# Two feed-forward products spread over four macro steps, and a reordered setup, in a three-layer graph attention kernel

**Profile.** The page is one execution under the profiler, slowest core; times in us unless marked ns, Lnnn a source line. Parts: engine busy times, 40 slices in busy tenths (PEclk is TensorE's granted clock), DMA queues, the critical chain, the costliest instruction groups (busy, mean ns, idle before and its releaser), DMA issues. The chain is left out here.

```text
span 6672.3 us, 133172 instructions
## 1 busy us (share of the span) xinstructions
PE 5200.3 (78%) x31689; PEld 3849.0 (58%) x31689; DVE 4348.2 (65%) x11815; ACT 4155.3 (62%) x8236; POOL 4769.5 (71%) x5032
## 2 busy tenths in 40 slices
PE   5677777777777578888878878768888888888887
PEld 4555555555555456555555555545666666666665
DVE  3566666666666466676666666656666777676665
ACT  3555555555555466666666666646666766666675
POOL 2777777777777577777777777757777777777773
PEclk8788888888888788887888888877888888888888
DMA  8555555555555455555555555545555555555453
GB/s 175 146 151 148 147 147 151 147 148 151 148 150 149 115 152 161 152 158 159 157 160 157 158 158 154 161 124 141 141 145 143 147 144 142 144 143 146 138 149 83
DMA packets 514259, 982.41 MB, mean 147 GB/s; under 512 B 133351, under 2 KB 313105, under 8 KB 513534
## 3 DMA queue, kind: packets, MB, share of 16 engines
q0 software_dynamic: 240336, 676.91, 37.8%
q1 hardware_dynamic: 266398, 290.22, 14.4%
q10 hardware_dynamic: 6800, 6.76, 0.4%
HBM read 926.23 MB, written 47.15 MB: 146 GB/s over the span
## 5 line engine op out<-in xcount | busy, mean ns | idle before, releaser
L857 POOL DMA_INDIRECT gbuf_e<-htab,src_t x4992 | 4747.9, 951 | 1778.9 <-issue 1500.4
L1098 PE MATMUL psum<-gbuf_e,onehot_e 128*128 128x264 f32 (+1 forms) x9984 | 3150.8, 463 | 84.3 <-DVE gbuf_e L1293 83.3
L1098 PEld LDWEIGHTS psum<-gbuf_e,onehot_e 128*128 128x128 f32 x9984 | 2175.1, 229 | 543.9 <-issue 92.4
L1293 DVE TENSOR_TENSOR gbuf_e<-gbuf_e,psum 128x1024 f32<-128x1024 f32 x1248 | 1495.4, 1216 | 222.5 <-ACT psum L897 204.8
L872 ACT ACTIVATE onehot_e<-iota,nd_t 128x128 f32<-128x128 f32 x4992 | 1496.2, 388 | 49.0 <-PE psum L1098 48.5
L1304 DVE TENSOR_TENSOR acc<-acc,psum 128x264 f32 (+1 forms) x2496 | 1064.5, 426 | 658.4 <-PE psum L1098 586.5
L1085 PE MATMUL psum<-a_dst,onehot_t_e 128*128 x14976 | 790.8, 170 | 82.8 <-issue 55.1
L1085 PEld LDWEIGHTS psum<-a_dst,onehot_t_e 128*128 128x128 bf16 x14976 | 701.6, 100 | 214.3 <-issue 111.0
L1104 PE MATMUL psum<-ident,alpha_e 128*128 128x128 f32 x312 | 126.5, 405 | 895.1 <-DVE alpha_e L1323 895.0
L887 ACT ACTIVATE onehot_t_e<-dl_e,pidx 128x2048 bf16<-128x2048 bf16 x312 | 621.5, 1992 | 255.3 <-DMA dl_e<-nd_dram 255.3
L897 ACT ACTIVATE psum<-dif_e 128x128 f32<-128x128 f32 x312 | 87.4, 280 | 1060.1 <-DVE dif_e L1368 1014.2
(11 more groups left out here) (250 smaller groups left out, 4812.2 us busy)
## 6 DMA issues: line engine op xcount, KB each, us to landing
dl_e<-nd_dram SPq DMA_DIRECT2D x312, 512.0 KB
gbuf_e<-htab,src_t POOLq DMA_INDIRECT x4992
ea_e<-in_ea_b SPq DMA_DIRECT2D x1664, 16.0 KB
link_e<-link_dram SPq DMA_DIRECT2D x312, 64.5 KB
htab<-row_e SPq DMA_DIRECT2D x98, 132.0 KB
link_dram<-link SPq DMA_DIRECT2D x13, 516.0 KB, 18.1
htab<-row_s ACTq DMA_DIRECT2D x25, 264.0 KB
own_row_e<-htab SPq DMA_DIRECT2D x49, 132.0 KB
```

Source lines behind the costliest of these rows:

```text
L857: pool.indirect_dma_start(out=gbuf[:, M % SLOTS, t, 0:ROW], out_offset=None, in_=d["htab"][l], in_offset=bass.IndirectOffsetOnAxis(ap=m["s ...
L1098: last = X.matmul(psM[:, step % banks, 0:W], onehot[:, M % 2, t + j, :], gbuf[:, M % SLOTS, t + j, :], start=j == 0, stop=j == J - 1)
L1293: V.tensor_tensor(rows, rows, exP[:, t, :].unsqueeze(3).to_broadcast([P, 4, H, C]), ALU.mult).then_inc(weighted, 1)
```

**Timings so far.**

| what | us |
|---|---|
| time, median of 3 runs (lowest to highest) | 6682.52 (6682.09 to 6682.77) |
| profiled execution, its own time | 6674.01 |
| its span | 6672.3 |
| busy: TensorE matmul, VectorE, ScalarE, GpSimd | 5200.3, 4348.2, 4155.3, 4769.5 |
| GpSimd gathers (line 857): busy, idle before | 4747.9, 1778.9 (1500.4 of it issue) |
| sums by one-hot matmul (line 1098): busy | 3150.8 |
| first and second feed-forward products (lines 1171, 1189): busy | 229.7, 193.9 |

**Reference program.**

```python
def gat_conv(x, src, dst, edge_attr, W, att_src, att_dst, W_e, att_e, bias, n_nodes):
    xp = (x @ W).reshape(-1, Hh, C)
    a_src = jnp.einsum('nhc,hc->nh', xp, att_src)
    a_dst = jnp.einsum('nhc,hc->nh', xp, att_dst)
    a_edge = edge_attr @ w_e
    alpha = jax.nn.leaky_relu(a_src[src] + a_dst[dst] + a_edge, NEG_SLOPE)
    m = jax.ops.segment_max(alpha, dst, num_segments=n_nodes)
    ex = jnp.exp(alpha - m[dst])
    alpha = ex / (segment_sum(ex, dst)[dst] + 1e-16)
    return segment_sum(xp[src] * alpha[:, :, None], dst).reshape(n_nodes, Hh * C) + bias
...
    out = agg.reshape(N, HEADS * HEAD_DIM) + xn @ W_res + bias
    out = layer_norm(out, ln2_g, ln2_b)
    ff = gelu_tanh(out @ ffn_w1 + ffn_b1) @ ffn_w2 + ffn_b2
    return out + ff
...
x = _layernorm(x + _L0_gnn_ref(...))   # two gat_conv, N = 6250, F = 256, H = 8
x = _layernorm(x + _L1_gnn_ref(...))   # self loops, residual, feed-forward
```

**Change tried.** In the last phase the eight first products of a duo go over two macro steps, four in each, and each window's second products take a step of their own, so a duo takes four steps. The normalised rows are turned one step later, and their turned copies have two buffers. The row `brow2`, before added by a one-row matmul in `downs`, is added to the stored rows by VectorE in the second layer (`node_sum`). In the setup the transposes of the next pair of tiles are issued ahead of the projections of this pair, with two buffers of inputs and of turned inputs. The projected rows replace the inputs in `acc` and are stored from there by the SyncE queue. The stores of the tables go to the GpSimd queue. The weights of the second layer are prepared after the indices of the edge blocks. Of the 13 link stores one stays in the setup; the others are issued in the first six macro steps of the first layer, two in each.

```diff
-UP_AT = {ready_macro(duo_ranks(k)[-1]) + 3: k for k in range(DUOS)}
-DOWN_AT = {M + 1: k for M, k in UP_AT.items()}
-SUM_AT = {M + 2: k for M, k in UP_AT.items()}
-
-
-ORDERS_AT, COLUMNS_AT, SEL_AT, TURN_AT = 2, 4, 8, 16
+UP_FIRST = {}
+for k in range(DUOS):
+    UP_FIRST[k] = max(ready_macro(duo_ranks(k)[-1]) + 4, UP_FIRST[k - 1] + 4 if k else 0)
+UP_AT = {M + a: (k, a) for k, M in UP_FIRST.items() for a in range(2)}
+DOWN_AT = {UP_FIRST[i // 2] + 2 + i % 2: i for i in range(WINDOWS)}
+SUM_AT = {M + 1: i for M, i in DOWN_AT.items()}
+OUT_AT = {UP_FIRST[k] + 5: k for k in range(DUOS)}
+
+
+ORDERS_AT, COLUMNS_AT, SEL_AT, TURN_AT = 3, 6, 9, 17
...
-        x_all = m["acc"][:, :, :].rearrange("p t c -> p (t c)")[:, 0:TILES * F].rearrange("p (t c) -> p t c", c=F)
-        h_in = sb("h_in", [P, 2, F])
-        h_t = sb("h_t", [P, 2, KT, P])
-        row = sb("row", [P, 2, 2, ROW])
-        a_dst = sb("a_dst", [P, TILES, H])
+        tile_rows = m["acc"]
+        h_in = sb("h_in", [P, 2, 2, F])
+        h_t = sb("h_t", [P, 2, 2, KT, P])
...
-                sp.wait_ge(ends_ready, 1)
-                for a in range(3):
-                    sp.dma_start(d["ends"][a, 1:TP + 1].rearrange("(c p) -> c p", p=P),
-                                 ends_t[a * NC:(a + 1) * NC, :]).then_inc(ends_out, 16)
-                sp.dma_start(d["ends"][1:2, 0:1], pads[:, :]).then_inc(ends_out, 16)
-                sp.dma_start(d["ends"][0:1, TP + 1:TP + 2], pads[:, :]).then_inc(ends_out, 16)
-                sp.wait_ge(nd_ready, 1)
-                sp.dma_start(d["nd"].rearrange("(c p) e -> p c e", p=P), nd16[:, :, :]).then_inc(nd_out, 16)
-                sp.wait_ge(ends_out, 16 * 5)
-                for i, (r, at) in enumerate(((0, 1), (0, 2), (1, 0), (1, 1), (2, 1))):
-                    sp.dma_start(fr[:, i, :], d["ends"][r, at:at + T].rearrange("(m t) -> m t", t=G)
-                                 ).then_inc(ends_back, 16)
+                for i in range(PAIRS):
+                    sp.wait_ge(row_ready, 2 * i + 2)
+                    sp.dma_start(load_pair(d["htab"][0], i), tile_rows[:, 2 * i:2 * i + 2, 0:ROW]).then_inc(row_out, 16)
                 sp.wait_ge(link_ready, 1)
-                for c in range(NC):
-                    if c == 4:
-                        sp.wait_ge(tab_ready, 1)
-                        sp.dma_start(d["tab"], tab[:, :]).then_inc(tab_out, 16)
-                    sp.dma_start(d["link"][c * P:(c + 1) * P, :, :],
-                                 link[:, c, :].unsqueeze(1).to_broadcast([P, H, P + 1])
-                                 ).then_inc(link_out[min(c, 1)], 16)
-                sp.wait_ge(tab_out, 16)
-                sp.wait_ge(nd_out, 16)
+                sp.dma_start(d["link"][0:P, :, :], link[:, 0, :].unsqueeze(1).to_broadcast([P, H, P + 1])
+                             ).then_inc(m["link_out"][0], 16)
+                sp.wait_ge(row_out, 16 * PAIRS)
...
+                pool.wait_ge(nd_ready, 1)
+                pool.dma_start(d["nd"].rearrange("(c p) e -> p c e", p=P), nd16[:, :, :]).then_inc(nd_out, 16)
+                pool.wait_ge(ends_ready, 1)
+                for a in range(3):
+                    pool.dma_start(d["ends"][a, 1:TP + 1].rearrange("(c p) -> c p", p=P),
...
+                pool.wait_ge(tab_ready, 1)
+                pool.dma_start(d["tab"], tab[:, :]).then_inc(tab_out, 16)
+                pool.wait_ge(tab_out, 16)
+                pool.wait_ge(nd_out, 16)
...
-                dve.wait_ge(w_in, 16 * WL)
-                weights(1)
...
+                dve.wait_ge(w_in, 16 * WL)
+                weights(1)
                 weights(2)
...
-                    if i >= 1:
-                        act.wait_ge(h_tr, 2 * i)
-                    X.activation(h_in[:, :, :], x_all[:, 2 * i:2 * i + 2, :], ACT.Relu).then_inc(act_ready, 1)
+                    if i >= 2:
+                        act.wait_ge(h_tr, 2 * (i - 1))
+                    X.activation(h_in[:, i % 2, :, :], tile_rows[:, 2 * i:2 * i + 2, 0:F], ACT.Relu
+                                 ).then_inc(act_ready, 1)
+
+                def turned(i):
+                    for b in range(2):
+                        act.wait_ge(h_tr, 2 * i + b + 1)
+                        if i >= 2:
+                            act.wait_ge(proj, 2 * (i - 1))
+                        X.activation(h_t[:, i % 2, b, :, :], psum[:, b, 0:F].rearrange("p (k n) -> p k n", k=KT),
+                                     ACT.Copy).then_inc(h_t_ready, 1)
+
+                def node_rows(i):
+                    for b in range(2):
+                        act.wait_ge(proj, 2 * i + b + 1)
+                        X.activation(tile_rows[:, 2 * i + b, 0:ROW + H], psum[:, 2 + b, 0:ROW + H], ACT.Copy
+                                     ).then_inc(row_ready, 1)
 
                 activations(0)
+                activations(1)
+                turned(0)
                 for i in range(PAIRS):
-                    for b in range(2):
-                        act.wait_ge(h_tr, i * 2 + b + 1)
-                        if i >= 1:
-                            act.wait_ge(proj, i * 2 + b - 1)
-                        X.activation(h_t[:, b, :, :], psum[:, b, 0:F].rearrange("p (k n) -> p k n", k=KT), ACT.Copy
-                                     ).then_inc(h_t_ready, 1)
+                    if i + 2 < PAIRS:
+                        activations(i + 2)
                     if i + 1 < PAIRS:
-                        activations(i + 1)
-                    act.wait_ge(proj, i * 2 + 2)
-                    if i >= 2:
-                        act.wait_ge(row_out[i % 2], i // 2 * 16)
-                    X.activation(row[:, i % 2, :, :], psum[:, 2:4, 0:ROW], ACT.Copy).then_inc(row_ready, 1)
-                    X.activation(a_dst[:, 2 * i:2 * i + 2, :], psum[:, 2:4, ROW:ROW + H], ACT.Copy
-                                 ).then_inc(adst_ready, 1)
+                        turned(i + 1)
+                    node_rows(i)
                     if i == SEL_AT:
                         act.wait_ge(ps_done, 4)
                         X.activation(m["headsel"][:, :], psI[:, 128:128 + H], ACT.Copy).then_inc(sel_ready, 1)
-                    act.wait_ge(row_ready, i + 1)
-                    act.dma_start(load_pair(d["htab"][0], i), row[:, i % 2, :, :]).then_inc(row_out[i % 2], 16)
-                for b in range(2):
-                    act.wait_ge(row_out[b], 16 * ((PAIRS + 1 - b) // 2))
...
-                def nodes(i):
+                def turn(i):
                     pe.wait_ge(act_ready, i + 1)
                     for b in range(2):
                         if i >= 1:
-                            pe.wait_ge(h_t_ready, i * 2 + b - 1)
+                            pe.wait_ge(h_t_ready, 2 * (i - 1) + b + 1)
                         for k in range(KT):
-                            last = M.transpose(psum[:, b, k * P:(k + 1) * P], h_in[:, b, k * P:(k + 1) * P],
+                            last = M.transpose(psum[:, b, k * P:(k + 1) * P], h_in[:, i % 2, b, k * P:(k + 1) * P],
                                                m["ident"][:, :])
                         last.then_inc(h_tr, 1)
+
+                def project(i):
                     for b in range(2):
-                        pe.wait_ge(h_t_ready, i * 2 + b + 1)
-                        if b == 0 and i >= 1:
-                            pe.wait_ge(adst_ready, i)
+                        pe.wait_ge(h_t_ready, 2 * i + b + 1)
+                        if i >= 1:
+                            pe.wait_ge(row_ready, 2 * (i - 1) + b + 1)
                         for k in range(KT):
-                            last = M.matmul(psum[:, 2 + b, 0:ROW + H], h_t[:, b, k, :], m["wx"][0][:, k, :],
+                            last = M.matmul(psum[:, 2 + b, 0:ROW + H], h_t[:, i % 2, b, k, :], m["wx"][0][:, k, :],
                                             start=k == 0, stop=k == KT - 1)
                         last.then_inc(proj, 1)
...
+                turn(0)
                 for i in range(PAIRS):
-                    nodes(i)
+                    if i + 1 < PAIRS:
+                        turn(i + 1)
+                    project(i)
...
+                    if l == 0 and 2 * M + 1 < NC:
+                        for c in range(2 * M + 1, min(2 * M + 3, NC)):
+                            sp.dma_start(d["link"][c * P:(c + 1) * P, :, :],
+                                         m["link"][:, c, :].unsqueeze(1).to_broadcast([P, H, P + 1])
+                                         ).then_inc(m["link_out"][1], 16)
...
-                def gelus(k, q):
+                def gelus(k, c):
                     n = len(duo_ranks(k)) * P
-                    if k == 0 and q == 0:
+                    if k == 0 and c == 0:
                         act.wait_ge(fold_ready, 1)
-                    if q == 0 and k >= 1:
+                    if c == 0 and k >= 1:
                         act.wait_ge(down, 2 * k)
```

(182 more changed lines are left out.)

69 lines of the change are left out of this document (31 added, 38 removed).

**Estimate beforehand.** GpSimd's gathers were taken to pace the layers, in the last also waiting for TensorE's sums. The terms were 6682.5 - 65 (wait) - 22 (setup) + 3 (moved stores) + 6 (tail), about 6604 us, range 6560 to 6645.

**After the run.** Change in run time: -1.8%.

The changed kernel takes 6564.3 us (median of 4 runs, 6547.54 to 6569.36) against 6682.31 us (4 runs of the kernel before). The ratio is 0.9821, 95% interval 0.9803 to 0.984. The profiled execution of the changed kernel took 6564.14 us; its span is 6562.4 us, 109.9 us less than that of before.

What follows compares the result with a forecast made beforehand.

Steps and rivals of the forecast that it cites:

- 65 us of the 96.6 us wait: Last layer: of the gathers' 96.6 us wait for TensorE's sums to free a slot, 65 us were to go.
- TensorE's 17.8 us of work in a mean step: Last layer: TensorE's 17.8 us per step is below the gathers' 20 us, so products spread over four steps fit.
- the 31.6 us of the wait that it left: Last layer: wait expected to stay, for some 2 us per step left by the average and VectorE-TensorE chain waits.
- both steps of a duo: Last layer before: the two steps holding a duo's products outrun what three slots can hide, causing the 96.6 us wait.
- the first gather 22 us earlier: Setup: with the link stores gone and the projections pipelined, the first gather, at 147.57 us before, starts 22 us earlier.
- 3 us for the link stores: First layer: moved stores share the first six steps with gathers leaving half the DMA share free; cost 3 us.
- 6 us for one more window's products: End: one more window's second products fall behind the last step; 4 us, with its residual part 6 us.
- The strongest way to a slower time: Every step TensorE-bound, 96.6 us stay, moved stores outweigh setup savings, tail grows: 6700 us; chance 0.04 slower by over 0.2%.

**Why the time was in the range, and which steps were mis-sized.**

**The main cause.** The largest part of the gain is in the last layer, 64.5 of the 109.9 us between the profiled spans, and it is the gathers' wait for a free slot: 96.6 us before, 30.2 us after. Two edits together remove it: the products spread over four steps, and the one-row matmuls taken off TensorE. With the products bunched again the wait was 84.5 us and the kernel took 6620.38 us; with the one-row matmuls put back it was 84.6 us and the kernel took 6625.21 us; with both undone it was 112.6 us and the kernel took 6653.42 us, where the kernel before took 6668.27 us beside it. The later turning and the products' new places within a step won nothing that the runs show: with both edits undone and these two left in, the layer was 15.5 us longer than before. Nearly all the rest of the gain is the setup, 46.5 us.

**Last layer.** The prediction counted 65 us of the 96.6 us wait; the layer lost 64.5 us. The size was right, but a step under it was not, so the agreement within 0.5 us is partly luck. It argued that TensorE's 17.8 us of work in a mean step are below the 20 us of the gathers, so the same products would fit once spread, and it named the one-row matmuls only in passing. With the products spread and these matmuls left, no step type had TensorE busy for more than 18.14 us, yet the four steps of a duo lasted 21.82, 21.28, 21.45 and 20.14 us, and the layer gained 12 us. The end behind the last gather was 7.0 us longer than before in that kernel. A step with products is TensorE's work and, in the spread kernels, some 2.5 to 4 us in which TensorE waits; in the filled steps of before that was 0.5 us. In the last layer of the changed kernel 190.9 us of TensorE's idle time ended with VectorE's logits and 86.6 us with its maxima, before 88.8 and 91.0 us: the prediction knew of such waits but priced them only in the 31.6 us of the wait that it left. Without the matmuls the steps with second products last 19.72 and 18.79 us and make up part of what those with first products, 22.02 and 21.50 us, lose against the gathers. The prediction also took both steps of a duo in the kernel before for too long; the one with most of the first products was (23.85 us), the one with second products hardly (20.18 us).

A one-row matmul is not a cheap one. The Trainium skill, page "TensorE: Matmul & The Clock Gate", section "Why this matters for your kernels", says that a single matmul over 32 rows takes as long as one over 128. The trace agrees for one row in that it saves nothing: with the one-row matmuls put back, one of their records took 557 ns, against 424 ns for one of the 128-row products of the same width in the same kernel, with two records for each window. The two stand at different places of a step, so why the one-row record is the longer one is not shown.

**Setup.** The prediction had the first gather 22 us earlier; it came 46.5 us earlier, from 147.57 to 101.07 us. The mechanism was right and the term mis-sized. The moved link stores alone, on the kernel before, brought it to 127.43 us, 20.1 us, about the whole of the estimate. Without the pipelining the changed kernel's first gather started at 111.15 us, so that is worth 10.1 us. The last 16.3 us were not isolated; the prediction had no term for them. What the traces show of them is the time from one pair of tiles to the next in the setup's loop: 3.69 us before, and 2.86 us with the projected rows kept in place but no pipelining. The last row copy then starts at 106.52 us, against 122.48 us with the link stores alone moved. Kernels with the same setup differ by up to 4 us in their first gather, so each part is that uncertain. The estimate looked at the waits of the last pairs, beside the link stores, and not at the period of all.

**Moved stores and tail.** The prediction charged 3 us for the link stores moved into the first layer; that layer became 1.7 us longer, and with the stores moved alone it was not longer. The tail, from the last gather to the end, was charged 6 us for one more window's products and became 2.2 us shorter, 77.84 us against 80.07. Two kernels with the end of before took 80.07 and 85.17 us there, so 2.2 us are within the scatter, and the 6 us are not seen. With the one-row matmuls left in the spread kernel the tail was 87.05 us: their removal may have paid for the window, but this is one profile.

**The sum.** Of the difference between forecast and result, 6604 to 6564.3 us, the setup is 24.5 us and the tail 8.2 us. Some 8 us more come from the start of the sum: it starts from the median of before, 6682.5 us, and the profiled execution of before took 6674.01 us. The result lies 4 us above the lower end of the range. The strongest way to a slower time that the prediction named, all four steps bound by TensorE with its waits, did occur in the layer when the one-row matmuls were left in: 84.6 us of the wait stayed.

**What to carry to other kernels.**

Compare a step's length, not an engine's busy time, with the stage that paces it: here 17.93 us of TensorE in a step made 21.45 us, because the waits within the step came on top. Look for the small instruction that tips a step over the pace: one-row matmuls with 0.94 us of busy time for each window were worth 52 us of the last layer with the products spread; VectorE does that addition in the second layer, which became 1.6 us longer. Where a loop of equal pairs stands ahead of everything else, read its undisturbed period (3.69 us before, 2.27 us after) before reading the waits at its end.

**What the runs showed of the hardware that was not expected.**

TensorE's granted clock in the last layer, a mean between its levels of 1.2 and 2.4 GHz, rose from 0.82 to 0.88 with the change; it was 0.84 with the products bunched and 0.86 with the one-row matmuls back. The sums, the same matmuls in all kernels, took 457 ns before and 446 ns after. In the kernel before the clock was lowest in steps without products (mean 0.766), in which TensorE waits for the gathers, and highest in the steps with second products, which follow the filled steps (0.961). With the one-row matmuls back in the spread kernel, the granted clock in the two steps with second products was 0.90 and 0.91, against 0.97 and 0.94 without them, and TensorE's busy time in such a step rose by 2.2 and 1.4 us, more than the 0.94 us of the matmuls. How much of the gain is this clock was not separated from the work itself: no run changed one without the other.

A wait that three slots seem to hide is not hidden when the gathers run without pause: GpSimd issues one gather each 1.25 us and has no spare time to catch up. Before, 23 steps of 3.85 us over the 20 us of 16 gathers make 88.6 us, close to the 96.6 us that were waited. With the gathers let in half a step earlier the wait was still 75.7 us, and of the 25.6 us by which the layer became shorter, 13.6 came back behind the last gather.
